# Row filters stored in two parts, and constant loads moved from SyncE's queue to GpSimd's, in a fused convolution, attention and feed-forward kernel

**Profile.** One profiled execution on the slowest core, in us unless ns is written; L12 is line 12 of the kernel. 1 busy time (PEld: TensorE's weight loads), 2 busy tenths in 40 slices (PEclk: granted clock), 3 DMA queues, 4 the chain that ended last, 5 costly groups with the idle time before them and its releaser, 6 DMA issues.

```text
span 3826.0 us, 82889 instructions
## 1 busy us (share of the span) xinstructions
PE 3700.5 (97%) x21010; PEld 2697.4 (71%) x21010; DVE 2907.6 (76%) x9340; ACT 2465.9 (64%) x5250; POOL 1668.9 (44%) x2412
## 2 busy tenths in 40 slices
PE   5899998999999999999999999999999999999985
PEld 3455555777777777777777777777777777777773
DVE  2333345688888888888888888888888888888875
ACT  3344443577767777777777677777767776767764
POOL 1111113455555555555544444445544445545531
PEclk8999998999999999999999999999999999999996
DMA  6677763544444444544444454545445555544432
GB/s 166 173 182 192 183 173 108 140 139 135 132 130 135 133 133 134 140 133 134 138 135 135 134 140 137 139 137 141 136 137 139 141 139 139 141 137 139 129 110 59
DMA packets 401383, 533.56 MB, mean 139 GB/s; under 512 B 217998, under 2 KB 377991, under 8 KB 381959
## 3 DMA queue, kind: packets, MB, share of 16 engines
q1 hardware_dynamic: 386986, 512.20, 48.6%
q10 hardware_dynamic: 14336, 20.64, 2.5%
HBM read 296.22 MB, written 236.50 MB: 139 GB/s over the span
## 4 chain that ended last, share of the span: by engine, by line
PE 67%; POOL 8%; issue 5%; DVE 4%; DMA 1%; ACT 0%; POOLq 0%; DVEq 0%; SPq 0%; ACTq 0%
PE psum L1153 13%; PE psum L1159 12%; PE psum L1196 8%; POOL h_norm L841 6%; PE psum L1184 5%; PE psum L1173 5%; PE psum L1225 5%; PE psum L1207 3%; PE psum L1248 3%; PE psum L1255 3%; PE psum L1218 3%; PE psum L1232 2%; PE psum L1206 2%; PE psum L1205 2%; PE psum L1165 2%
## 5 line engine op out<-in xcount | busy, mean ns | idle before, releaser
L813 POOL TENSOR_TENSOR scales<-planes,minus_half 112x4 f32<-112x4 f32 (+1 forms) x479 | 633.9, 1325 | 859.1 <-DVE planes L996 798.7
L870 POOL TENSOR_TENSOR both<-plus,minus 128x224 f32<-128x224 f32 (+2 forms) x768 | 464.0, 625 | 739.7 <-DVE minus L1062 671.1
L1159 PE MATMUL psum<-hid,w_sb 128*96 128x448 f32 x1344 | 542.1, 539 | 0.1
L1153 PE MATMUL psum<-hn,w_sb 96*128 96x448 f32 x1344 | 540.3, 542 | 0.9 <-ACT hn L891 0.8
L525 DVE TENSOR_SCALAR conv_h<-c_psum,c_bias 112x448 f32<-112x448 f32 x192 | 199.1, 1038 | 367.9 <-PE c_psum L475 367.9
L906 ACT ACTIVATE hid<-psum,b_sb 128x448 f32<-128x448 f32 x672 | 411.2, 634 | 86.1 <-PE psum L1153 50.2
L475 PE MATMUL c_psum<-c_xt,c_toeplitz 128*112 128x448 f32 x1152 | 460.3, 542 | 3.5 <-issue 3.5
L841 POOL TENSOR_SCALAR h_norm<-planes,scales 112x96 f32<-112x96 f32 x868 | 452.8, 534 | 0.4 <-PE psum L1146 0.3
L924 ACT ACTIVATE uw<-psum,spec 128x224 f32<-128x224 f32 (+2 forms) x768 | 360.0, 523 | 136.4 <-PE psum L1196 133.8
L1196 PEld LDWEIGHTS psum<-inner_dft,conv_h 112*128 112x128 f32 x2816 | 367.9, 193 | 60.1 <-issue 50.4
L1153 PEld LDWEIGHTS psum<-hn,w_sb 96*128 96x128 f32 x1344 | 250.7, 190 | 198.1 <-issue 170.1
(11 more groups left out here) (105 smaller groups left out, 6870.4 us busy)
## 6 DMA issues: line engine op xcount, KB each, us to landing
outer_spectrum<-outer SPq DMA_DIRECT2D x224, 336.0 KB
conv_h<-outer_spectrum SPq DMA_DIRECT2D x32, 1764.0 KB, 10.9
planes<-x SPq DMA_DIRECT2D x96, 392.0 KB, 10.4
h_tokens<-conv_h SPq DMA_DIRECT2D x24, 1568.0 KB, 7.3
planes<-x SPq DMA_DIRECT2D x32, 1176.0 KB, 7.4
residual_stream<-t SPq DMA_DIRECT2D x224, 168.0 KB, 2.2
inner_inverse<-unmixed SPq DMA_DIRECT2D x224, 168.0 KB, 2.2
t_old<-residual_stream SPq DMA_DIRECT2D x224, 168.0 KB, 2.6
```

What stands on the lines that cost most here:

```text
L813: nc.gpsimd.tensor_tensor(scales[which][:, at:at + w], su[:, :, 5], minus_half[:, 0:w], ALU.pow).then_inc(ready.sem, 1)
L870: last = nc.gpsimd.tensor_tensor(both[:, g % 2, kind, 0:w, k * PT // 2:(k + 1) * PT // 2], half(plus), half(minus), ALU.subtract if k else ...
L1153: pe.matmul(bank("M1", c, m, CW, 128), w1_sb[:, m * 128:(m + 1) * 128], hn[:, c * CW:(c + 1) * CW], start=True, stop=True).then_inc(m1_mad ...
L1159: last = pe.matmul(dst, w2_sb[:, m, :], hid[:, c % 2, m, :], start=(m == 0), stop=(m == KF - 1))
```

**Starting point.**

| | before |
|---|---|
| time, median of 3 runs | 3828.0 us (3821.72 to 3832.11) |
| the profiled execution's own time | 3827.79 us |
| its span in the trace | 3826.0 us |
| TensorE busy | 3700.5 us (97% of the span) |
| VectorE, ScalarE, GpSimd busy | 2907.6, 2465.9, 1668.9 us |
| DMA, mean rate | 139 GB/s |

**Reference program.**

```python
def _L0_conv_ref(x, conv_w, conv_b, ln_g, ln_b, w1, b1, w2, b2, layer_scale):
    h = jax.lax.conv_general_dilated(x, conv_w, window_strides=(1, 1), padding=((3, 3), (3, 3)),
                                     dimension_numbers=('NCHW', 'OIHW', 'NCHW'), feature_group_count=dim)
    h = h + conv_b[None, :, None, None]
    ...
# reference():
x = _L0_conv_ref(x, ...)
t = _to_tokens(x)
t = t + _L1_attn_ref(_ln_t(t), ...)
t = t + _L1_ffn_ref(_ln_t(t), ...)
x = _from_tokens(t, x)
```

**Change tried.** The row filters of the first 8 channels (two steps) are stored to DRAM under a semaphore of their own, ScalarE's queue fetches the filters of both steps back, and then it stores the other 88 channels. ScalarE lays out the first step's Toeplitz matrices ahead of moving its transposed blocks, and waits for the second store before its loop. VectorE waits for both stores before its first write over their source. The 58 loads of constants are issued by GpSimd, after its block copy of each of the first four steps, in place of SyncE.

```diff
+        first_rows_stored = ctx.enter_context(nc.semaphore("c_first_rows_stored"))
...
@@ block.sync
-            def load_weights(n):
-                for dst, src in loads[n::EARLY]:
-                    sp.dma_start(dst, src, allow_slow_non_contiguous=True).then_inc(weights_loaded, 16)
-
-            parts(sp, part, load_weights)
+            parts(sp, part)
...
@@ block.gpsimd
-            parts(pool, part)
+            def load_weights(n):
+                for dst, src in loads[n::EARLY]:
+                    pool.dma_start(dst, src, allow_slow_non_contiguous=True).then_inc(weights_loaded, 16)
+
+            parts(pool, part, load_weights)
...
@@ block.scalar
+            def store_rows(first, end, stored):
+                for row in range(BR):
+                    act.dma_start(f_dram[row:row + 1, first:end, :].rearrange("o c f -> (o c) f"),
+                                  row_filters[first:end, row, :, :].rearrange("p x t -> p (x t)")).then_inc(stored, 16)
+
             act.wait_ge(rows_made, BR)
-            for row in range(BR):
-                act.dma_start(f_dram[row:row + 1, :, :].rearrange("o c f -> (o c) f"),
-                              row_filters[:, row, :, :].rearrange("p x t -> p (x t)")).then_inc(rows_stored, 16)
-            act.wait_ge(rows_stored, 16 * BR)
+            store_rows(0, 2 * CC, first_rows_stored)
+            act.wait_ge(first_rows_stored, 16 * BR)
             load_filters(0, 0)
+            load_filters(1, 1)
+            store_rows(2 * CC, C, rows_stored)
             act.wait_ge(pads_zeroed, 3)
+            for c in range(CC):
+                lay_out(0, 0, 0, c)
             for k in range(NT):
                 move_out(0, 0, k)
-            load_filters(1, 1)
-            for c in range(CC):
-                lay_out(0, 0, 0, c)
+            act.wait_ge(rows_stored, 16 * BR)
...
@@ block.vector
             dve.wait_ge(consts_loaded, 32)
+            dve.wait_ge(first_rows_stored, 16 * BR)
+            dve.wait_ge(rows_stored, 16 * BR)
```

**Effect.** The kernel needs nearly the same time, 0.29% less.

The changed kernel took 3818.07 us (median of 7 runs, 3815.22 to 3819.51) against 3831.32 us for the kernel before (7 runs, 3821.72 to 3834.0). The ratio is 0.9971, with a 95% interval of 0.9962 to 0.9981: faster by some 13 us by the medians, and by 7 to 15 us by the interval.

The account below looks back on a forecast made before the run. TensorE was taken to set the pace, with no idle time from 200 to 500 us, so idle time saved earlier reaches the end. 14 + 18 + 2 - 4 = 30 us gained gave 3798 us, range 3786 to 3819 us.

Parts of the forecast that it names:

- the start: Ahead of TensorE's first product: a smaller first filter store lands earlier, so fetch, layout and moves do too; about 14 us gained.
- The 1 or 2 us given back: Inside step 0, VectorE and ScalarE wait for the rest of the filter store; may cost 1 or 2 us.
- The rest of the row filters' store: The second store, awaited inside step 0, should land at 33 to 38 us, when four PSUM banks are about full.
- The waits for inputs: TensorE's three later waits for blocks, 18.1 us, go once the constants leave SyncE's queue; 18 us gained.
- lowered clock: After TensorE's waits for blocks, about 2 us of lowered clock go with them.
- GpSimd's issuing: On GpSimd, 15 loads a step beside a 3.52 us copy in about 21.5 us; a few microseconds lost, 4 summed.
- The way to the slower side: GpSimd loads cost 3 us or more, four steps take about 48 us each; about 3880 us; chance of slower 0.07.

**Why the prediction was wrong in its size.**

The prediction was: 30 us faster; the kernel became 13 us faster (ratio 0.9971). The main cause of that gain is the move of the constants' loads out of SyncE's queue: alone, with the row filters as before, it made the kernel 12.6 us faster. The direction was right, the sum was more than twice too large, and the step that failed is the start, the row filters' part.

**The start (forecast: 14 us gained, 1 or 2 given back; found: 3.3 us lost).** The step said that a store of a twelfth of the bytes lands at about 11 us, the fetched filters at 18 to 20 us, and the first product follows at about 29 us. The small store landed at 18.6 us, the filters at 37.4 us, and the first product started at 47.97 us in place of 43.12. The 1 or 2 us given back stood in no term of the sum. The error lies in the landing; from there to the first product the changed kernel took 10.6 us, about the 9 to 11 us that the forecast had. Two things stand behind it.

- *Transfers were sized by bytes.* Beside the input loads the small store moved its first packet only after 11 us, the time at which it was to have landed, and the fetch, issued at 18.56 us, only after 23 us. From 24 to 34 us the DMA engines moved near-equal counts of packets for the two queues (221 and 249), of 8.4 KB for SyncE's and 1.4 KB for the fetch. So few bytes did not mean an early landing, and a fetch issued 11.9 us earlier had its packets at about 36 us (a count that takes them in order) where it had had them at 36.5. With the inputs held back until the small store and the first fetch were through, the store landed 3.3 us after its issue in place of 13.4, the filters came at 22.5 us, and the first product at 31.66 us.
- *The new order on ScalarE had no price for a late fetch.* The diff puts the layout of four Toeplitz matrices ahead of the moves of the transposed blocks. The forecast took them in that order behind an early fetch. With the fetch late, the moves, which do not need it, wait with the layout, as do TensorE's second transposes. With the moves alone put back to the front the first product came at 38.55 us, 9.4 us earlier than after the change, although the fetch came no earlier (36.98 us), and the kernel took 3802.6 us, ratio 0.9949 (0.9932 to 0.9965) to the kernel before.

The rest of the row filters' store was to land at 33 to 38 us. In the two variants in which something waited for it, the one with the moves in front and the one with the inputs held back, it released ScalarE at 44.28 and 44.13 us.

**The waits for inputs (forecast: 18 us and 2 us of lowered clock gained; found: 19.4 us in the profile).** This step came out close to its size. TensorE's waits for the input blocks, the first one left out, fell from 18.1 to 2.0 us, and the granted clock in the two worst steps rose from 0.85 and 0.94 to 1.00. With the constants' move alone, the row filters as before, the kernel took 3809.59 us, ratio 0.9965 (0.9952 to 0.9977): as much as the whole measured gain. Alone it left a wait of 3.60 us, so that steps 1 to 5 gained 15.0 us and not 19.4. The row filters' part alone made the kernel slightly slower, ratio 1.0012 (1.0003 to 1.0022).

**GpSimd's issuing (forecast: about 4 us lost; found: none from the issuing).** The forecast had 15 loads a step; there are 14 or 13. Fourteen took GpSimd about 8 us (51.80 to 59.84 us), beside a copy of 3.5 us in a step of 21.3, and it sat idle for over 12 us ahead of each of the next four copies, three of which waited for input data and one for TensorE. The way to the slower side, 3 us or more for each load, would have needed over five times what was measured (0.53 us for a typical one); its four steps of 48 us in place of 21.5 add up to 106 us of new waits, not 90. What the move may have cost lies elsewhere: the input of step 5, with 492 packets of constants from GpSimd's queue beside it, took 18.9 us from issue to copy, and that of step 7, with none, 15.0 us. No run parts the constants from the input in time, so this is not shown to be the cause of the waits that are left.

**What stays open.** The profiles put the end of the convolution 16.0 us earlier, the runs give 7 to 15 us; the unchanged code behind it varied by 7 us between six profiles, so the remainder is not assigned to anything. Nor is it settled why the kernel lost 6.9 us in steps 1 to 5 with the constants' move alone and 2.6 us with the filters' part as well; each is one profile. Open too is why the store and the fetch moved no packet for 5 to 6 us beside the inputs. The moves in front and the inputs held back were not run together.

**What to carry to other kernels.**

A small transfer beside large ones need not be an early one: count packets per queue in the stretch where it runs, and ask what the other queues still hold. Here splitting the store left the fetched filters at 37 us; holding back the inputs as well brought them to 22.5 us, at the price of a wait of 6.53 us for the next step's blocks. When work is reordered around a wait, list for each engine what now stands behind the wait without needing it. And waits for data can come from the issue order on one queue: 13 small loads in front of an input made it go out 17 us later, and an engine with idle time can issue them instead; the copy behind that input came 10.6 us earlier.

**What the runs showed of the hardware.**

- The 32 rows of 3 KB of the small store took 3.3 us from issue to release with the inputs held back, and 13.4 us beside them, four times as long; for the first 6 of these 13.4 us none of its packets moved.
- A load issued by GpSimd took it 0.5 to 0.8 us, those of 4-byte elements included (2.17 us for four), where SyncE's queue had been held for 7.36 us by four of them.
- With a wait of 3.60 us on TensorE a step took 6.9 us more, at a granted clock of 0.88: six products behind the wait took 4.69 us in place of 2.42. The steps with waits of 0.56 and 1.42 us in the kernel after had a granted clock of 1.00.
